# Decoder layer on eight cores: scalar_tensor_tensor for VectorE's SBUF operations, key inputs loaded first, new orders on every engine

## Chip, cores and metric

One Trainium2 chip, all eight cores, one launch. Each core computes two of the 16 sequences and nothing is exchanged between cores. The metric is device time in microseconds of the slowest core; lower is better.

## The reference, cut to what matters

One post-norm decoder layer on `x` (16 sequences, 112 rows, 256 features) with a context of 375 rows by 192 features:

```python
x = layernorm(x + self_attn(x))          # causal, one head of 256; inner residual + layernorm, then Wfc
x = layernorm(x + cross_attn(x, ctx))    # 16 heads of 16; scores clipped to +-10000; a NaN anywhere -> mean of V
x = layernorm(x + ffn(x))                # fp4_linear(silu(fp4_linear(x, Wg)) * fp4_linear(x, Wu), Wd)
# fp4_linear quantises both operands in blocks of 16: scale = max(max|block| / 6, 1e-12), nearest of 8 magnitudes
```

## The kernel before

Each engine's program is a list of small steps written out by hand in the order in which they run (PE L538 to L675, ACT L825 to L925, DVE L1155 to L1260, POOL L1373 to L1437, SP L215 to L277). Steps are joined by semaphores, and an engine that waits at a step holds all that stands behind it. `b` is one of the core's two sequences.

**Front.** SP issues all loads on one queue: `xT`, `wqk`, `wv`, `rows`, `x_nat`, `wfc`, then `columns`, `xwkv`, `cT` (the key inputs), `xwq`, `w_gate`, `xwo`. PE does nine warm-up matmuls (`WARM`), self-attention, then keys, values and queries of the cross-attention. Queries and keys are each split into three bf16 parts (`queries_high`, `queries_left`, `queries_middle`, `queries_least`, and the same of keys), and SP copies the parts into `qst[b]` and `kst[b]` (`stack_queries`, `stack_keys`, 12 DMAs for each sequence).

**Cross-attention.** For each of eight pairs of heads, PE writes scores (`scores(b, pair)`), and DVE takes the row maxima from PSUM (`maxima`, L1038). `shifts(b, halves)` (L1043 to L1055) clamps the maxima and splits them into three bf16 parts in five tiny operations on SBUF tiles `nmx` and `mparts`: two `tensor_scalar`, three `tensor_tensor`. It runs for half 0 and half 1 of sequence 0, and once for both halves of sequence 1. After it, PE recomputes the scores with keys on partitions (`scores_turned(b, n)`, n = 0 to 19: per group of four heads a shift, a floor and three key tiles), and ACT takes exponents (`weights(b, n)`, L769 to L785). `clip` (L1060) bounds four heads at a time, `heads_of` multiplies by the values, and `heads_out`, `turn_att`, `project_att`, `x2_moments`, `x2_normed` finish the block.

**Weights.** POOL quantises `w_gate`, `w_up`, `w_down` (w = 0, 1, 2) in quarters: `weight_grid`, `weight_add`, `weight_subtract`, `weight_out`, 48 instructions of `tensor_tensor` on SBUF. They need DVE's `scales_of(w, 0..3)` and ACT's `magnitude(w)` and `binade(w)`. POOL also computes 1/sqrt of each layernorm (`root`, L1293 and L1295).

**A check of all inputs for NaN** streams the other sequences through `scan` (`load_scan`, `scan_product`, 11 pieces).

**Tail.** `quantize_x`, gate and up products, SiLU, `hidden`, `quantize_hidden`, down product, `y_moments`, `y_normed`, and one output DMA for each sequence.

Of the kernel before, what the change touches and what calls it, by code (L numbers as in the profile page):

```python
# [19 lines left out]
HH = H // 2  # L20
# [29 lines left out]
WARM = 9  # L50
# [17 lines left out]
def decoder_layer(nc, x_own, xT_in, ctxT_in, scan_in, Wqk, Wv, Wfc, columns_in, rows_in, xWq, xWkv, xWo,  # L68
                  w_gate, w_up, w_down, out):
    ctx = ExitStack()  # L70
    with ctx:
# [12 lines left out]
        clampc, silu_table = sb("clampc", [KP, 1]), sb("silu_table", [KP, 1])  # L84
        mhalf, lowest = sb("mhalf", [128, NB]), sb("lowest", [128, 1])
# [129 lines left out]
        def _(sp):  # L215
            sp.dma_start(xT[:], xT_in).then_inc(qk_in, 16)
            sp.dma_start(wqk[:], Wqk).then_inc(qk_in, 16)
            sp.dma_start(wv[:], Wv).then_inc(v_in, 16)
            sp.dma_start(rows[:].rearrange("p r d -> p (r d)"), rows_in.partition_broadcast(N)).then_inc(x_in, 16)
            sp.dma_start(x_nat[:], x_own).then_inc(x_in, 16)  # L220
            sp.dma_start(wfc[:], Wfc).then_inc(late_in, 16)
            for to, of in ((columns, columns_in), (xwkv, xWkv), (cT_both, ctxT_in)):
                sp.dma_start(to[:], of).then_inc(keys_in, 16)  # L223
            sp.dma_start(xwq[:], xWq).then_inc(cross_in, 16)
            sp.dma_start(raw[0][:], w_gate).then_inc(ffn_in[0], 16)

# [5 lines left out]
            def stack_queries(b, part):  # L232
                sp.wait_ge((q_hi, q_mid, q_low)[part], (DK, 1, 1)[part] * (b + 1))
                for row in QUERY_ROWS[part]:
                    sp.dma_start(qst[b][row:row + HD], qparts[b][:, part]).then_inc(queries_stacked[b], 16)  # L235

# [11 lines left out]
            load_output_weight()  # L248
            stack_keys(0, 0)
            stack_keys(0, 1)  # L250
            load_weight(1, w_up)
# [4 lines left out]
            load_weight(2, w_down)  # L256
            stack_keys(1, 2)
            stack_keys(1, 0)
# [3 lines left out]
            stack_keys(1, 1)  # L262
            load_scan(0)
            load_scan(1)
# [15 lines left out]
        def _(pe):  # L280
# [234 lines left out]
            def up(b, u):  # L515
                half_product(bank[up_bank[b][u]], wguT[1], b, u).then_inc(up_ps, 1)
# [26 lines left out]
            self_values(0)  # L543
            self_scores(0)
            self_scores(1)
            self_values(1)
            turn_probabilities(0)
            self_product(0)
            turn_probabilities(1)
            keys(0, 0)  # L550
            keys(0, 1)
            turn_h(0)
            self_product(1)
            project_h(0)
            keys(1, 0)
            turn_h(1)
            turn_x1(0)
# [942 lines left out]
```

## Time and profile before

| | |
|---|---|
| median of 3 runs | 145.58 us (144.98 to 146.89) |
| the profiled execution, its device time | 145.79 us |
| span of its slowest core (core 5), on which all times below are taken | 143.9 us |
| spans of the eight cores | 136.8 to 143.9 us |
| busy: PE, DVE, ACT, POOL | 102.4, 103.1, 61.7, 63.1 us |

A row of a timeline gives start, duration, engine, line, operation, tiles written and read, and how many instructions were merged; in brackets the idle time before it and what ended it. Tile names stand without their buffer numbers, so `wt<-raw` is any of the weight buffers, and `vs` also holds the later `x2`. A long duration of an instruction includes time in which it had been started and could not go on.

### The profile page before, as it was taken

Reading aid. Unit: us, or ns where it says so; the run is one execution under the profiler, and the core shown is the slowest. Engines: PE = TensorE matmul, PEld = TensorE weight load, DVE = VectorE, ACT = ScalarE, POOL = GpSimd, SP = SyncE. Lnnn points to the kernel's source line nnn. Section 1 sums busy time; section 2 is a strip of 40 time slices with the busy share of each in tenths; the row PEclk is TensorE's granted clock in tenths of the full one; section 3 lists DMA queues with packets and bytes.
Section 4 is the critical chain, followed back from the end, with each engine's and each line's share of the span. In section 5 each row is a group of like instructions: output and inputs, shape, how many; then the busy total and the mean of one; then the engine's idle time right before and its main releaser. Section 6 shows DMA issues by size and latency. Waiting matters only on the chain.

```text
span 143.9 us, 1860 instructions; the slowest of 8 cores (136.8 to 143.9 us)
## 1 busy us (share of the span) xinstructions
PE 102.4 (71%) x639; PEld 66.8 (46%) x639; DVE 103.1 (72%) x164; ACT 61.7 (43%) x152; POOL 63.1 (44%) x94
## 2 busy tenths in 40 slices
PE   5498689949936999699740002999997599496760
PEld 2186354638622766556410001676575366264540
DVE  5812421869995999759999999922599826999941
ACT  3010543353378038688950001365874391534200
POOL 7103020264669995069999995000008102122222
PEclk9968955595985579779996555555999999999996
DMA  6799930599469989996676000000000000000011
GB/s 101 193 118 270 261 156 0 95 115 153 162 135 243 128 87 145 324 321 197 205 233 273 0 0 0 0 5 0 0 5 0 0 0 5 0 0 0 0 32 32
DMA packets 7224, 14.37 MB, mean 100 GB/s; under 512 B 2480, under 2 KB 4368, under 8 KB 7216
## 3 DMA queue, kind: packets, MB, share of 16 engines
q1 hardware_dynamic: 7216, 14.26, 43.6%
q8 instruction: 5, 0.08, 0.2%
q14 instruction: 3, 0.02, 0.1%
HBM read 11.04 MB, written 0.23 MB: 78 GB/s over the span
## 4 chain that ended last, share of the span: by engine, by line
DVE 38%; PE 34%; DMA 11%; SPq 5%; POOL 3%; issue 3%; ACT 3%; POOLq 0%; DVEq 0%; ACTq 0%
PE ps L282 32%; DVE mparts L1049 12%; DMA cT<-in_ctxT 9%; DVE nmx L1038 4%; DMA kst<-kparts 3%; DVE qparts L1024 2%; DVE fsc L941 2%; PE ps L285 2%; SPq L223 2%; POOL rstd L1295 2%; DVE raw L950 2%; DVE raw L947 1%; POOL rstd L1293 1%; DVE raw L949 1%; SPq L235 1%
## 5 line engine op out<-in xcount | busy, mean ns | idle before, releaser
L1049 DVE TENSOR_SCALAR mparts<-nmx 112x8 bf16<-112x8 f32 (+1 forms) x3 | 18.1, 6045 | 0.0
L1038 DVE TENSOR_REDUCE nmx<-ps 112x2 f32<-112x750 f32 x16 | 14.4, 934 | 4.3 <-PE ps L282 4.2
L784 ACT ACTIVATE prob<-ps 125x448 f32<-125x448 f32 x24 | 12.9, 543 | 6.2 <-PE ps L282 5.9
L282 PE MATMUL ps<-qst,kst 99*125 99x112 bf16 (+1 forms) x104 | 14.6, 269 | 0.8 <-ACT prob L784 0.3
L1293 POOL TENSOR_SCALAR rstd<-mv 112x1 f32<-112x1 f32 x4 | 2.1, 521 | 28.4 <-DVE mv L972 28.4
L1060 DVE SCALAR_TENSOR_TENSOR prob<-prob,floor_b 125x1344 f32<-125x1344 f32 x8 | 12.1, 1549 | 3.1 <-ACT prob L784 3.1
L282 PE MATMUL ps<-identb,mparts 112*3 112x112 bf16 x32 | 3.1, 231 | 15.5 <-DVE mparts L1055 15.4
L282 PEld LDWEIGHTS ps<-qst,kst 99*125 99x125 bf16 (+1 forms) x104 | 10.6, 163 | 6.7 <-issue 2.1
L282 PE MATMUL ps<-kst,qst 96*112 96x375 bf16 x32 | 9.8, 401 | 4.4 <-DMA kst<-kparts 2.9
L1321 POOL TENSOR_TENSOR wt<-raw,wsc 128x352 f32<-128x352 f32 x12 | 10.8, 932 | 4.1 <-DVE wsc L965 4.1
L680 ACT CAST qst<-ps 3x448 bf16<-3x448 f32 x8 | 4.0, 524 | 17.1 <-PE ps L282 17.0
L282 PE MATMUL ps<-cT,xwkv 96*128 96x375 f32 x16 | 9.6, 758 | 1.2 <-DMA cT<-in_ctxT 1.2
L282 PEld LDWEIGHTS ps<-identb,mparts 112*3 112x3 bf16 x32 | 1.7, 91 | 18.0 <-DVE mparts L1055 15.9
L1310 POOL TENSOR_TENSOR raw<-wt,wsc 128x352 f32<-128x352 f32 x12 | 9.2, 797 | 0.0
L282 PE MATMUL ps<-prob,vx 125*32 125x112 f32 x192 | 8.0, 312 | 1.4 <-DVE prob L1060 0.7
L282 PE MATMUL ps<-xwkv,cT 96*125 96x256 f32 x24 | 8.0, 501 | 0.0
L282 PEld LDWEIGHTS ps<-kst,qst 96*112 96x112 bf16 x32 | 3.7, 154 | 7.7 <-issue 4.4
L282 PEld LDWEIGHTS ps<-cT,xwkv 96*128 96x128 f32 x16 | 4.9, 324 | 4.4 <-issue 2.8
L282 PEld LDWEIGHTS ps<-xwkv,cT 96*125 96x125 f32 x24 | 6.2, 261 | 1.6
L282 PEld LDWEIGHTS ps<-prob,vx 125*32 125x32 f32 x192 | 5.6, 130 | 2.9 <-issue 1.4
L285 PE MATMUL ps<-ident,raw 128*128 128x128 f32 (+1 forms) x34 | 5.9, 296 | 1.1 <-ACT wuT L680 1.1
L282 PE MATMUL ps<-xT,wqk 128*128 128x224 f32 x16 | 5.0, 490 | 2.3 <-DMA wqk<-in_Wqk 2.3
(163 smaller groups left out, 243.1 us busy)
## 6 DMA issues: line engine op xcount, KB each, us to landing
scan<-in_scan SPq DMA_DIRECT2D x9, 500.5 KB, 5.0
kst<-kparts SPq DMA_DIRECT2D x12, 187.5 KB, 6.5
wqk<-in_scan SPq DMA_DIRECT2D x2, 500.5 KB, 6.1
raw<-in_w_gate SPq DMA_DIRECT2D x1, 704.0 KB, 11.9
raw<-in_w_up SPq DMA_DIRECT2D x1, 704.0 KB, 9.0
raw<-in_w_down SPq DMA_DIRECT2D x1, 704.0 KB, 6.3
qst<-qparts SPq DMA_DIRECT2D x12, 56.0 KB, 3.3
cT<-in_ctxT SPq DMA_DIRECT2D x1, 562.5 KB, 12.5
```

Source lines behind the costliest of these rows:

```text
L223: sp.dma_start(to[:], of).then_inc(keys_in, 16)
L282: return nc.tensor.matmul(o, l, r, start=start, stop=stop)
L285: return nc.tensor.transpose(o, i, idt)
L680: return nc.scalar.copy(o, i)
L784: nc.scalar.activation(prob[i][:, c, :], at[0:KP, 0:G * N], ACT.Exp, scale=SCALE, accum_out=wsum[b][:, KC * i + c:KC * i + c + 1]).then_in ...
L941: return nc.vector.tensor_reduce(sc_, blocks(src), X, ALU.max, apply_absolute_value=True)
L1038: nc.vector.tensor_reduce(nmx[b][:, half, 1, first:first + 2], ps[0:N, at * 512:(at + 2) * 512].rearrange("p (j k) -> p j k", j=2)[:, :, 0 ...
L1049: nc.vector.tensor_scalar(part[:, :, 0, :], neg[:, :, 1, :], CLAMP / SCALE, -CLAMP / SCALE, ALU.min, ALU.max).then_inc(shift_step, 1)
L1060: nc.vector.scalar_tensor_tensor(out=prob[i][:], in0=prob[i][:], scalar=1.0, in1=fl, op0=ALU.min, op1=ALU.max).then_inc(clip_ok[i], 1)
L1293: nc.gpsimd.tensor_scalar(rstd[:, b:b + 1], mean_var[:, b, 1:2], EPS, None, ALU.add).then_inc(root_step, 1)
L1310: return nc.gpsimd.tensor_tensor(blocks(to), blocks(grid), wide(scales, P), ALU.mult)
L1321: last = nc.gpsimd.tensor_tensor(blocks(wt0[w % 2][:, cols]), blocks(raw[w][:, cols]), wide(wsc[w][:, WBLK:][:, blks], 128), ALU.mult)
```

## The change

1. `nc.vector.tensor_scalar`, `tensor_tensor` and `tensor_copy` whose tensors all lie in SBUF become `scalar_tensor_tensor` in `quantize` (n = 1), `scales_of`, `normed`, `queries_least`, `shifts`, `find_nan`, `nan_mask`. Where there was no second tensor, a new constant tile `least` (three columns, set by three memsets) or the input itself is read as one. `queries_middle` no longer casts `qrest`: it computes the part from PSUM, by two operations with a bf16 output.
2. SP's loads go `xT`, `wqk`, then the key inputs, `wv`, `x_nat`, `rows`, `wfc`, `xwq`, `w_gate`, `w_up`. `w_down` is issued after the first two parts of keys of sequence 0 are stacked, and `xwo` after the first piece of the scan.
3. `WARM` is 18 in place of 9, and two single warm-up matmuls stand in the self-attention. `up` has waits of its own.
4. The orders of all five engines are written anew. Of what matters below: `values(1)` goes ahead of the first cross scores; `keys(0, 0)` goes ahead of `self_values(0)`; `scales_of` of all three weights (but for the last step) go ahead of `maxima(0, 0)`; `clip(0, 0)` and `clip(0, 1)` go between the maxima of sequence 1; `x2_moments(0)` goes behind the clips.

```diff
-                    return nc.vector.tensor_scalar(sc_, sc_, QMAX, 1e-12, ALU.mult, ALU.max)
+                    return nc.vector.scalar_tensor_tensor(out=sc_, in0=sc_, scalar=QMAX, in1=least[0:P, 0:1].broadcast_to([P, sc_.free_size()]), op0=ALU.mult, op1=ALU.max)
...
-                nc.vector.tensor_scalar(src[:, b, :], src[:, b, :], mv[:, b, 0:1], rstd[:, b:b + 1], ALU.subtract, ALU.mult).then_inc(done, 1)
+                nc.vector.scalar_tensor_tensor(out=src[:, b, :], in0=src[:, b, :], scalar=mv[:, b, 0:1], in1=rstd[:, b:b + 1].broadcast_to([N, D]),
+                                               op0=ALU.subtract, op1=ALU.mult).then_inc(done, 1)
...
+                low = least[0:N, 1:2].unsqueeze(2).broadcast_to([N, halves.stop - halves.start, HH])
-                nc.vector.tensor_scalar(neg[:, :, 0, :], neg[:, :, 1, :], CLAMP / SCALE, -CLAMP / SCALE, ALU.min, ALU.max).then_inc(shift_step, 1)
+                nc.vector.scalar_tensor_tensor(out=neg[:, :, 0, :], in0=neg[:, :, 1, :], scalar=CLAMP / SCALE, in1=low, op0=ALU.min, op1=ALU.max).then_inc(shift_step, 1)
-                nc.vector.tensor_scalar(part[:, :, 0, :], neg[:, :, 1, :], CLAMP / SCALE, -CLAMP / SCALE, ALU.min, ALU.max).then_inc(shift_step, 1)
+                nc.vector.scalar_tensor_tensor(out=part[:, :, 0, :], in0=neg[:, :, 1, :], scalar=CLAMP / SCALE, in1=low, op0=ALU.min, op1=ALU.max).then_inc(shift_step, 1)
-                nc.vector.tensor_tensor(neg[:, :, 2, :], neg[:, :, 0, :], part[:, :, 0, :], ALU.subtract).then_inc(shift_step, 1)
+                nc.vector.scalar_tensor_tensor(out=neg[:, :, 2, :], in0=neg[:, :, 0, :], scalar=1.0, in1=part[:, :, 0, :], op0=ALU.mult, op1=ALU.subtract).then_inc(shift_step, 1)
...
             def queries_middle(b):
-                dve.wait_ge(q_rest, DK * (b + 1))
-                nc.vector.tensor_copy(qparts[b][:, 1], qrest[:, :, seq_of(b)]).then_inc(q_mid, 1)
+                for m in range(DK):
+                    dve.wait_ge(q_hi, DK * b + m + 1)
+                    last = nc.vector.scalar_tensor_tensor(out=qparts[b][:, 1, m], in0=bank[2 * b + m][:, 0:N], scalar=bqT[:, m:m + 1], in1=qparts[b][:, 0, m],
+                                                          op0=ALU.add, op1=ALU.subtract)
+                last.then_inc(q_mid, 1)
...
+            load_self()
+            load_keys()
+            load_values_weight()
+            load_x()
+            load_projections()
+            load_weight(0, w_gate)
+            load_weight(1, w_up)
             stack_keys(0, 0)
             stack_keys(0, 1)
-            load_weight(1, w_up)
+            load_weight(2, w_down)
```

DVE's new order from the first layernorm to the end of the maxima:

```python
residual_h(0); normed(hs 0); keys_left(0, 1); inverse_sum(1); scales_of(0, 0); scales_of(0, 1)
residual_x1(0); residual_h(1); normed(x1s 0); scales_of(0, 2); scales_of(0, 3); normed(hs 1)
scales_of(1, 0); scales_of(1, 1); scales_of(1, 2); queries_middle(0); scales_of(1, 3)
residual_x1(1); queries_left(0); keys_left(1, 0); normed(x1s 1); queries_least(0); keys_left(1, 1)
scales_of(2, 0); scales_of(2, 1); scales_of(2, 2); queries_middle(1); queries_left(1); queries_least(1)
maxima(0, 0..3); shifts(0, half 0); maxima(0, 4); scales_of(2, 3); maxima(0, 5..7); shifts(0, half 1)
clip(0, 0); maxima(1, 0); maxima(1, 1); clip(0, 1); maxima(1, 2..7); shifts(1, both); clip(0, 2) ...
```

## Rows read from the trace of the kernel before

**Rows 1.** The page's costliest groups: line, operation, count | busy us, mean ns | idle.
```profile
L1049 DVE TENSOR_SCALAR mparts<-nmx 112x8 bf16<-112x8 f32 (+1 forms) x3 | 18.1, 6045 | 0.0
L1038 DVE TENSOR_REDUCE nmx<-ps 112x2 f32<-112x750 f32 x16 | 14.4, 934 | 4.3 <-PE ps L282 4.2
```

**Rows 2.** Timeline of DVE around the last shifts: start us, us, engine, line.
```profile
70.78 0.73 DVE L1047 TENSOR_SCALAR nmx<-nmx 112x16 f32<-112x16 f32 x1
71.43 17.00 DVE L1049 TENSOR_SCALAR mparts<-nmx 112x16 bf16<-112x16 f32 x1
88.76 0.17 DVE L1055 TENSOR_TENSOR mparts<-nmx,mparts 112x16 bf16<-112x16 f32 x1
```

**Rows 3.** Timeline of POOL in the same stretch, first and last of 20 instructions.
```profile
71.45 1.28 POOL L1365 TENSOR_TENSOR vs<-x1s,rows 112x512 f32<-112x512 f32 x1
...
83.91 4.49 POOL L1310 TENSOR_TENSOR raw<-wt,wsc 128x352 f32<-128x352 f32 x6
```

**Rows 4.** Line L1047 alone, on core 0: min/median/max ns.
```profile
L1047 DVE TENSOR_SCALAR nmx<-nmx x3: 172/985/16935, 44.7 to 68.3; 112x8 f32<-112x8 f32 x2, 112x16 f32<-112x16 f32 x1
```

**Rows 5.** Timeline of DVE: the first maxima, first and last of the first shifts.
```profile
45.06 3.69 DVE L1038 TENSOR_REDUCE nmx<-ps 112x2 f32<-112x750 f32 x4 [1.64 <-PE ps L282]
48.79 0.33 DVE L1047 TENSOR_SCALAR nmx<-nmx 112x8 f32<-112x8 f32 x1
...
51.80 0.85 DVE L1055 TENSOR_TENSOR mparts<-nmx,mparts 112x8 bf16<-112x8 f32 x1
```

**Rows 6.** Lines L950 and L1060 alone: min/median/max ns, first and last start.
```profile
L950 DVE SCALAR_TENSOR_TENSOR raw<-wt,raw x4: 524/526/989, 127.4 to 134.4; 112x352 f32<-112x352 f32 x4
L1060 DVE SCALAR_TENSOR_TENSOR prob<-prob,floor_b x8: 1528/1551/1560, 65.0 to 109.0; 125x1344 f32<-125x1344 f32 x8
```

**Rows 7.** Timeline of POOL: the weights' first, after its idle stretch, beside a clip.
```profile
34.03 0.78 POOL L1321 TENSOR_TENSOR wt<-raw,wsc 128x352 f32<-128x352 f32 x1 [2.97 <-DVE wsc L965]
62.30 0.94 POOL L1329 TENSOR_TENSOR wt<-wuT,wt 128x352 f32<-128x352 f32 x1 [6.47 <-ACT wuT L693]
64.67 2.49 POOL L1321 TENSOR_TENSOR wt<-raw,wsc 128x352 f32<-128x352 f32 x1
```

**Rows 8.** The chain that ended last, in order of time, up to the first scores.
```profile
5.93 12.52 DMA cT<-in_ctxT
...
35.45 2.85 DVE qparts L1024
...
40.16 3.93 DMA kst<-kparts
```

**Rows 9.** Timeline of the DMA issues of SP, and the DMA view's time to landing.
```profile
25.55 3.39 SPq L230 DMA_DIRECT2D kst<-kparts  x5
28.98 0.59 SPq L238 DMA_DIRECT2D raw<-in_w_up  x1
raw<-in_w_gate SPq DMA_DIRECT2D x1, 704.0 KB, 11.9
raw<-in_w_up SPq DMA_DIRECT2D x1, 704.0 KB, 9.0
```

**Rows 10.** Windows: stretch, us, busy of the engines, granted clock, DMA share, GB/s.
```profile
89.00:101.00 12.00, 12.00 (x118) 7.66 (x119) 5.90 (x4) 6.20 (x16) 0.00 (x0) 0.53 0.01 1
101.00:109.00 8.00, 7.16 (x96) 5.01 (x96) 6.22 (x14) 6.63 (x21) 1.23 (x1) 1.00 0.01 2
```

**Rows 11.** Timeline of ACT: sequence 1's tenth and eleventh weights, and its last.
```profile
101.32 0.96 ACT L680 CAST qst<-ps 3x448 bf16<-3x448 f32 x2
...
108.04 0.54 ACT L784 ACTIVATE prob<-ps 125x448 f32<-125x448 f32 x1
```

**Rows 12.** Timeline of DVE in the tail: x2_moments(1).
```profile
118.26 0.42 DVE L1102 TENSOR_TENSOR vs<-ps,vs 112x256 f32<-112x256 f32 x1 [1.34 <-PE ps L282]
```

**Rows 13.** Groups of DVE instructions by form: 256 elements, old and new kind.
```profile
L976 DVE TENSOR_SCALAR vs<-vs,mv,rstd 112x256 f32<-112x256 f32 x4 | 1.7, 414 | 3.3 <-POOL rstd L1295 3.3
L947 DVE SCALAR_TENSOR_TENSOR kparts<-vs,fsc 112x256 f32<-112x256 f32 x2 | 0.8, 424 | 0.1
```

More of the change, by code:

```diff
@@ L215, in _ @@
         def _(sp):
[L216 to L225, printed above, removed]
             def stack_keys(b, part):
@@ L542, in _ @@
             self_keys(1)
-            self_values(0)
+            keep_warm(1, bank[7])
             self_scores(0)
             self_scores(1)
-            self_values(1)
[L547 to L552, printed above, removed]
+            keys(0, 0)
+            self_values(0)
+            turn_probabilities(0)
+            keep_warm(1, bank[7])
+            self_product(0)
+            keys(0, 1)
+            keys(1, 0)
+            turn_h(0)
+            turn_probabilities(1)
+            self_values(1)
+            project_h(0)
             self_product(1)
-            project_h(0)
-            keys(1, 0)
+            keys(1, 1)
+            turn_x1(0)
+            queries(0)
             turn_h(1)
-            turn_x1(0)
             project_h(1)
-            queries(0)
-            keys(1, 1)
             values(0)
@@ L563, in _ @@
             queries(1)
+            values(1)
             scores(0, 0)
@@ L566, in _ @@
             scores(0, 2)
+            mean()
             scores(0, 3)
-            values(1)
             scores(0, 4)
@@ L878, in _ @@
             weights(0, 19)
+            binade(2)
             weights(1, 0)
@@ L960, in scales_of @@
                     if n == 1:
-                        nc.vector.tensor_scalar(scales, scales, QMAX, 1e-12, ALU.mult, ALU.max).then_inc(w_step[w], 1)
+                        nc.vector.scalar_tensor_tensor(out=scales, in0=scales, scalar=QMAX, in1=least[:, 0:1].broadcast_to([128, WBLK]), op0=ALU.mult, op1=ALU.max).then_inc(w_step[w], 1)
                     elif n == 2:
@@ L1187, in _ @@
             scales_of(1, 2)
+            queries_middle(0)
             scales_of(1, 3)
+            residual_x1(1)
+            queries_left(0)
+            keys_left(1, 0)
+            normed(x1s, mv_x, rstd_x, 1, x1root_ok, x1_ok)
+            queries_least(0)
+            keys_left(1, 1)
+            scales_of(2, 0)
+            scales_of(2, 1)
+            scales_of(2, 2)
+            queries_middle(1)
             queries_left(1)
-            queries_middle(1)
+            queries_least(1)
             maxima(0, 0)
@@ L1202, in _ @@
             shifts(0, slice(1, 1 + 1))
-            scales_of(2, 1)
+            clip(0, 0)
             maxima(1, 0)
-            scales_of(2, 2)
-            scales_of(2, 3)
             maxima(1, 1)
+            clip(0, 1)
             maxima(1, 2)
-            clip(0, 0)
             maxima(1, 3)
@@ L1219, in _ @@
             clip(1, 0)
+            clip(1, 1)
             heads_out(0)
@@ L1222, in _ @@
             find_nan(0)
+            clip(1, 2)
             nan_mask(0)
             replace_nan(0)
-            clip(1, 1)
-            x2_moments(0)
-            clip(1, 2)
             clip(1, 3)
             find_nan(1)
+            x2_moments(0)
+            nan_mask(1)
+            heads_out(1)
             x2_normed(0)
             quantize_x(0, 0, 1, 2, 3)
+            replace_nan(1)
             quantize_x(0, 6, 7)
-            heads_out(1)
-            nan_mask(1)
-            replace_nan(1)
             x2_moments(1)
```

271 lines of the change are left out of this document (140 added, 131 removed).

## The prediction, made before the changed kernel was run

> **What bounds the kernel now.** I began with the page. Its list of costliest groups is headed by something that should cost nothing: three `tensor_scalar` on tiles of 8 or 16 columns (L1049 in `shifts`), 6045 ns each on average, 18.1 us in all, with no idle time before them [rows 1]. An instruction of that width takes 0.17 us elsewhere [rows 2]. The chain that ended last says whether that matters, and the timeline of DVE shows where. The one call is that of sequence 1: it starts at 71.43, lasts 17.00 us, and the shifts end at 88.93 [rows 2]. The timeline of POOL over the same stretch shows 20 weight instructions back to back from 71.45 to 88.40 [rows 3]. So DVE's instruction stood until POOL's queue ran dry, 0.03 us later. It is no accident of this core: on core 0 it is the instruction one line up, L1047, that stood for 16.9 us [rows 4], and each of the eight cores has one such stall of about 17 us, on L1047 (cores 0, 1, 3, 6) or on L1049 (2, 4, 5, 7). Nothing covers it. Sequence 0's exponents are over soon after it begins, and PE and ACT then wait for the shifts; the page's slices show both nearly empty there.
>
> Ahead of the stall, the chain in order of time goes from the landing of `cT` at 18.45 through the keys and the first layernorms to the cast of `queries_middle(0)`, 2.85 us long, and to the last copy into `kst`, which lands at 44.1 [rows 8]. The first maxima start at 45.06 [rows 5]. Behind the stall, PE works at a granted clock of 0.53 from 89 to 101 and of 1.00 from 101 on [rows 10]; that is, the idle stretch is followed by twelve microseconds at about the lower of its two levels. The last 35 us are a serial chain of DVE, PE and POOL steps.
>
> **What a `scalar_tensor_tensor` waits for beside a busy POOL.** This decides the case, and the trace has rows. Operations with two SBUF tensors, the form to which all become, met a working POOL many times. In the first shifts the five operations took 48.79 to 52.65 = 3.86 us, and the three `tensor_tensor` among them 0.85 to 0.96 each where 0.17 is their own time [rows 5, 2]: each waited for one POOL instruction (0.78 to 0.94) and then went. `scalar_tensor_tensor` itself: the longest L950 took 0.99 in place of 0.52, and no clip (L1060) over 1.56 [rows 6]. There it was POOL that stood: an instruction of 0.78 took 2.49 beside a clip [rows 7]. So a two-tensor operation waits for at most one POOL instruction, and POOL for at most one of it. Only `tensor_scalar` and the cast stood behind a whole run of POOL instructions. A `tensor_scalar` needn't (0.33 in row 48.79, [rows 5]), but it can.
>
> The Trainium skill (SBUF — State Buffer, Who interferes with whom) says that whichever of the two engines starts first holds the shared port pair for its whole instruction and that the other is blocked until then, and it counts a DVE operation with two SBUF inputs among those that contend with a GpSimd operation that reads. The rows on L1051 to L1055 agree. For L1049 the rule by itself would give a stall of one POOL instruction, at most 1.28 us, so the change would save hardly 1 us there; the measured 17.00 decides.
>
> **The change part by part**, on core 5, against its span of 143.9.
>
> *Waits in DVE's operations.* The durations themselves hardly change: 256 elements take 414 ns as `tensor_scalar`, 424 as `scalar_tensor_tensor` [rows 13]. The eight `normed` cost 0.1 us together; I count nothing. (The Trainium skill, VectorE: DVE Perf Modes, The perf-mode tier table, gives `tensor_scalar` on fp32 in SBUF twice the rate, which this would give up; by it the eight would cost about 1 us more. The two rows show no such rate here.)
>
> *Front: the first maxima, before at 45.06.* The key inputs are 951 of 1687 KB then ahead of them in the queue, where 2643 KB were; `cT` lands at about 12 in place of 18.45 [rows 8], and PE does its keys between the steps of self-attention. I walked the steps: `turn_h(0)` at about 19, first cross queries' parts at 29 to 33 in place of 38.3 and later, because `queries_middle` reads PSUM and cannot stand as the cast did (2.85). The copies would allow scores at 38. What is late next is `scales_of(2, 0)`, which now stands ahead of all maxima and waits for `w_down`. `w_gate` landed at 20.6, `w_up` behind it now at about 24.5. Before, five copies of keys and then `w_up` took from 25.55 to 38.0, 12.4 us [rows 9]; the same amount, with `w_down`, now ends at 24.5 + 12.4 = 37. Then 1.6 + 0.2 + 0.7 for the scales and 1.6 for the rest of the queries: 41.3. Gain 3.8; bounds 0 (copies crowded by three weights) and 7 (the walk by copies alone).
>
> *From the first maxima to the end of the last shifts, before 88.93 - 45.06 = 43.9.* DVE's work now is 16 maxima at 0.92 = 14.8 [rows 5], three shifts, two clips at 1.55 = 3.1 [rows 6], 0.2 of scales, and idle time for PE as before, 4.3 - 1.6 = 2.7 [rows 1, 5]. The shifts cost 5 x 0.17 = 0.9 beside an idle POOL and 3.86 beside a busy one. POOL's stream is some 8 us earlier than at 34.03 and its wait of 6.47 is gone, as `binade(1)` is moved ahead [rows 7]: without holds it would end at 88.4 - 8 - 6.5 = 74, and holds by clips (1.7 each, [rows 7]) take it to about 80. So it is busy in all three, and I take 11.6. Sum 32.4, gain 11.5; with idle POOL it would be up to 9 more. `values(1)`, which PE did between two maxima, is now behind the wait for the copies.
>
> *Sequence 1's exponents, before 88.93 to 108.6 = 19.7.* The second ten of twenty took 101.32 to 108.58 = 7.3 at clock 1.00, the first ten 12.4 at 0.53 [rows 10, 11]. Without the idle stretch both should go at 7.3, with 0.6 to start and 0.5 for a copy of heads: 15.7, gain 3.9; bound below 0, should the clock be low anyway.
>
> *Tail: from the last exponent to `x2_moments(1)`, before 118.26 - 108.6 = 9.7* [rows 12]. Now the last clip 1.55, heads 0.8, copy 0.55, turn 0.6, `heads_out` 0.7, turn and copy 1.1, `replace_nan(1)` behind four steps of `quantize_x(0)` to 6.6, projection 1.0: 7.7. Gain 1.9; bounds -1 and 3. From there on the steps and orders are the same.
>
> *Costing nothing:* three memsets on DVE before 6 us, when it waits for PE; nine more warm-up matmuls, since `wqk` lands at 7.5 and they end by about 7; `xwo` behind the scan's first piece, needed only at `project_att(0)`; `up`'s waits, met by `gate`'s. POOL's roots no longer meet clips, inside the tail's term.
>
> **Sum:** 143.9 - 3.8 - 11.5 - 3.9 - 1.9 = 122.8. The profiled execution took 145.79 around a span of 143.9, so 1.9 more: 124.7. That execution lies 0.2 over the median of 145.58. Ends of all bounds together: 111 and 137.
>
> **Rivals.**
>
> *Two-tensor operations stand as long as the others (the other side).* Place: `shifts(0, half 0)` at 45. If its first operation stood until POOL's stream ends at 74, there would follow 12 maxima (11.0), two shifts (1.7), clips 3.1, idle 2.7, scales 0.2: shifts end at 93, 4 later than 88.93, and the clock term falls away. 143.9 + 4 - 1.9 + 1.9 = 147.9, slower than before. It decides once an operation stands for more than some 23 us in all. For it: they contend at all. Against it: every row of the two-tensor kind, on eight cores, is within one POOL instruction [rows 5, 6].
>
> *POOL becomes late, as clips now hold it.* `w_up` must be ready when PE turns it, at about 41.3 + 32.4 + 15.7 + 3.5 = 93; POOL ends near 80. Each microsecond past 93 would cost one; to lose all the gain it would take 34 us of holds, over twenty clips. Unlikely: near 126 if it is felt at all; I count it in the forecast.
>
> *POOL has gaps or gives way more often.* Shifts at 0.9: 124.7 - 9 = 116. For it: `tensor_scalar` L1047 took only 0.33 beside a busy POOL, and POOL depends on ACT, which may be late.
>
> *The front gives nothing and the clock stays low.* The queue carries three weights ahead of the last copies, and PE is busier. 124.7 + 3.8 + 3.9 = 132.4. For it: the page's slices show low clocks in the busy stretch before the stall too.
>
> **How the numbers follow.** Forecast 0.67 (its own range 119 to 130), low case 0.14, high case 0.14, standing two-tensor operations 0.04, a mishap unforeseen 0.01. The range reaches from the low case to the high one, 116 to 132: 0.8. A difference of 2% (142.7, 148.5) is about what can be told from no change. Faster: the first three, 0.95. The rival at 147.9 lies on the bound, half same and half slower; with the rest 0.03 and 0.02.
>
> **What would show each step.** No DVE operation longer than its own time plus 0.95; L1049 near 0.17 to 0.97. POOL instructions of 2 to 2.5 us beside clips. First maxima near 41, with `scales_of(2, 0)` started just before by a landing of `w_down`. Shifts of sequence 1 over near 74, the last exponent near 89, `x2_moments(1)` near 97. No idle stretch of PE over 3 us after 40, and a granted clock above 0.9 in sequence 1's exponents. The prediction is wrong if a `scalar_tensor_tensor` stands beside a run of POOL instructions, if DVE waits for PE much longer than 2.7 us between maxima, or if PE waits for the weights.

## The result, and the profile after

The changed kernel takes 134.37 us (median of 4 runs, 133.2 to 141.02) where the kernel before takes 145.66 beside it: a ratio of 0.919, with an interval of 0.906 to 0.932. The prediction was 124.7 with a range of 116 to 132. The direction is right, the size is not: of the 20.9 us forecast, 11.3 came. Times are medians of all runs and ratios are taken from the fast ones alone, since in some executions several cores run at a lower granted clock and take some us more; in the two batches e11 to e14 and e15 to e18 the kernels with the new orders did so in most runs (e17, which is e10 once more, took 130.81 in place of 126.74), so these times are compared only within a batch.

The profiled execution took 134.03 us, and its slowest core, core 1, has a span of 132.2. Some of the page's groups, as in [rows 1] (line, operation, count | busy us, mean ns | idle):

```profile
L1062 DVE TENSOR_REDUCE nmx<-ps 112x2 f32<-112x750 f32 x16 | 14.5, 932 | 6.0 <-PE ps L297 5.8
L1085 DVE SCALAR_TENSOR_TENSOR prob<-prob,floor_b 125x1344 f32<-125x1344 f32 x8 | 14.6, 1835 | 3.0 <-ACT prob L803 3.0
...
L1358 POOL TENSOR_TENSOR wt<-wdT,wt 128x352 f32<-128x352 f32 x4 | 6.9, 1735 | 12.0 <-ACT wdT L712 12.0
...
L995 DVE SCALAR_TENSOR_TENSOR x1s<-x1s,mv_x,rstd_x 112x256 f32<-112x256 f32 x2 | 8.3, 4129 | 0.0
```

The three shifts that led the list are gone from it. But a group of two `normed` on L995 has a mean of 4129 ns where such an operation takes 0.48 us. DVE's timeline on core 1 shows one of the two (start us, us, engine, line):

```profile
31.49 0.60 DVE L1033 SCALAR_TENSOR_TENSOR krest<-ps,columns,kparts 128x375 f32<-128x375 f32 x1
32.10 7.78 DVE L995 SCALAR_TENSOR_TENSOR x1s<-x1s,mv_x,rstd_x 112x256 f32<-112x256 f32 x1
39.80 0.38 DVE L1052 SCALAR_TENSOR_TENSOR qparts<-hT,qparts 128x224 bf16<-128x224 f32 x1
```

and POOL's timeline over the same stretch shows what ran meanwhile:

```profile
31.50 0.57 POOL L1324 TENSOR_TENSOR rstd_x<-rstd_x,mhalf 112x1 f32<-112x1 f32 x1
32.04 1.81 POOL L1358 TENSOR_TENSOR wt<-wt 128x352 f32<-128x352 f32 x2
33.81 1.52 POOL L1350 TENSOR_TENSOR wt<-raw,wsc 128x352 f32<-128x352 f32 x2
35.29 1.80 POOL L1358 TENSOR_TENSOR wt<-wt 128x352 f32<-128x352 f32 x2
37.06 0.92 POOL L1363 TENSOR_TENSOR wt<-wt 128x352 f32<-128x352 f32 x1
37.94 0.78 POOL L1350 TENSOR_TENSOR wt<-raw,wsc 128x352 f32<-128x352 f32 x1
38.68 0.92 POOL L1363 TENSOR_TENSOR wt<-wt 128x352 f32<-128x352 f32 x1
```

This is the picture of [rows 2, 3], with other names: a DVE operation comes up beside a run of nine POOL instructions and ends 0.28 us after the last of them. All eight cores have it, 7.77 or 7.78 us each. It is a `scalar_tensor_tensor` with two SBUF tensors, `normed(x1s, 1)`. Everything behind it in DVE's queue (`queries_least(0)`, the last keys, the scales, the queries of sequence 1) comes 7.3 us late. PE waits too, for its next step is `turn_x1(1)`, and `queries(1)` and `values(1)` stand between it and the first scores:

```profile
39.94 0.64 PE L300 MATMUL ps<-ident,x1s 112*128 112x112 f32 x2 [5.22 <-DVE x1s L995]
```

The first maxima start at 46.90 to 48.36 on all cores, where they started at 37.60 to 45.06 before. Core 5, on which the forecast was made, had the latest front of all; on the other cores the change made it later by 5.8 us or more.

By stage, on core 1 (columns as in [rows 10]):

```profile
47.00:76.00 29.00, 24.49 (x174) 16.21 (x172) 24.22 (x35) 18.42 (x43) 14.13 (x15) 0.65 0.72 165
76.00:96.00 20.00, 15.89 (x226) 9.82 (x220) 16.57 (x17) 14.71 (x38) 19.04 (x15) 0.99 0.40 110
96.00:105.00 9.00, 7.95 (x48) 5.92 (x49) 5.51 (x18) 3.10 (x7) 2.70 (x5) 0.50 0.00 0
```

| stage | before, core 5 | after, core 1 | difference | forecast |
|---|---|---|---|---|
| start to first maxima | 45.06 | 47.07 | +2.0 | -3.8 |
| to the end of the last shifts | 43.9 | 29.0 | -14.9 | -11.5 |
| to the last exponent | 19.7 | 15.7 | -4.0 | -3.9 |
| to `x2_moments(1)` | 9.7 | 13.5 | +3.8 | -1.9 |
| to the end of the span | 25.6 | 27.0 | +1.3 | 0 |

The gain is in the second and third rows; two stages expected to gain have lost. In the tail, the last clip shows a part of why:

```profile
92.25 1.61 DVE L1122 COPY_PREDICATED attT<-nanmask,vmeanT 128x112 f32<-128x112 int32 x2
93.77 2.14 DVE L1085 SCALAR_TENSOR_TENSOR prob<-prob,floor_b 125x1344 f32<-125x1344 f32 x1
...
105.23 0.42 DVE L1128 TENSOR_TENSOR vs<-ps,vs 112x256 f32<-112x256 f32 x1 [1.60 <-PE ps L297]
```

The last exponent ends at 91.74 and the last clip at 95.91, 4.2 later, where it was 1.9 before: POOL's weights, which I had ended at 80, end at 99.37 and share these microseconds. Then PE runs at a granted clock of 0.50 from 95.9 to 105.2, the lower of its levels, after a busy stretch at 0.99. Core 4 goes through the same steps at 1.00. The windows from the last clip to `x2_moments(1)`, core 1 and then core 4:

```profile
95.90:105.20 9.30, 8.19 (x49) 6.16 (x50) 5.61 (x19) 3.10 (x7) 2.80 (x5) 0.50 0.00 0
94.80:101.70 6.90, 4.98 (x50) 3.66 (x51) 6.01 (x20) 3.09 (x7) 2.47 (x5) 1.00 0.00 0
```

So the clock costs core 1 some 2.4 us there.

### The profile page after: what moved, and what is told of

Read it like the earlier page. It is cut to its first block, busy times and chain, and to the rows that moved or that the text cites. A ratio compares the mean times of both kernels' runs of the same rounds, so it can differ in the third digit from the quotient of the medians.

```text
span 132.2 us, 1893 instructions; the slowest of 8 cores (130.2 to 132.2 us)
## 1 busy us (share of the span) xinstructions
PE 103.4 (78%) x650; PEld 68.5 (52%) x650; DVE 101.2 (77%) x169; ACT 61.8 (47%) x152; POOL 68.0 (51%) x94
## 4 chain that ended last, share of the span: by engine, by line
PE 55%; DVE 33%; ACT 5%; issue 3%; POOL 1%; POOLq 0%; DVEq 0%
PE ps L297 48%; PE ps L300 7%; DVE x1s L995 6%; DVE prob L1085 3%; DVE nmx L1062 2%; DVE mparts L1080 2%; DVE flag L1106 1%; DVE wsc L976 1%; DVE raw L969 1%; DVE nmx L1076 1%; ACT wuT L699 1%; DVE raw L1151 1%; DVE fsc L960 1%; DVE raw L966 1%; DVE krest L1033 1%
## 5 line engine op out<-in xcount | busy, mean ns | idle before, releaser
L1085 DVE SCALAR_TENSOR_TENSOR prob<-prob,floor_b 125x1344 f32<-125x1344 f32 x8 | 14.6, 1835 | 3.0 <-ACT prob L803 3.0
L297 PEld LDWEIGHTS ps<-qst,kst 99*125 99x125 bf16 (+1 forms) x104 | 11.5, 168 | 7.5 <-ACT prob L803 2.0
L1358 POOL TENSOR_TENSOR wt<-wdT,wt 128x352 f32<-128x352 f32 x4 | 6.9, 1735 | 12.0 <-ACT wdT L712 12.0
L1339 POOL TENSOR_TENSOR raw<-wt,wsc 128x352 f32<-128x352 f32 x12 | 12.0, 1022 | 0.0
L300 PE MATMUL ps<-ident,raw 128*128 128x128 f32 (+1 forms) x34 | 8.3, 389 | 0.9 <-ACT wuT L699 0.9
L297 PE MATMUL ps<-warm 128*128 128x512 bf16 x20 | 7.5, 541 | 1.4 <-DVE warm L1181 1.4
L995 DVE SCALAR_TENSOR_TENSOR x1s<-x1s,mv_x,rstd_x 112x256 f32<-112x256 f32 x2 | 8.3, 4129 | 0.0
L300 PEld LDWEIGHTS ps<-ident,raw 128*128 128x128 f32 (+1 forms) x34 | 6.1, 202 | 2.9 <-issue 2.6
L1339 POOL TENSOR_TENSOR wt<-raw,fsc 112x352 f32<-112x352 f32 x3 | 2.8, 929 | 9.1 <-DVE raw L969 9.1
L297 PE MATMUL ps<-scan,warm 128*128 128x501 bf16 (+1 forms) x18 | 6.4, 440 | 0.0
L297 PE MATMUL ps<-wuT,xqT 128*112 128x352 f32 x16 | 5.5, 463 | 1.0 <-ACT wdT L699 1.0
```

The costliest lines, as they stand in the source:

```text
L297: return nc.tensor.matmul(o, l, r, start=start, stop=stop)
L300: return nc.tensor.transpose(o, i, idt)
L995: nc.vector.scalar_tensor_tensor(out=src[:, b, :], in0=src[:, b, :], scalar=mv[:, b, 0:1], in1=rstd[:, b:b + 1].broadcast_to([N, D]), op0= ...
L1085: nc.vector.scalar_tensor_tensor(out=prob[i][:], in0=prob[i][:], scalar=1.0, in1=fl, op0=ALU.min, op1=ALU.max).then_inc(clip_ok[i], 1)
L1339: return nc.gpsimd.tensor_tensor(blocks(to), blocks(grid), wide(scales, P), ALU.mult)
L1358: nc.gpsimd.tensor_tensor(wt0[w % 2][:, cols], magnitudes[w][:, cols], wt0[w % 2][:, cols], ALU.add).then_inc(pool_added[w], 1)
```

## The experiments

Theory P says that something in the new form makes `normed(x1s, 1)` stand (its per-partition scalar, or its kind). Theory O says that orders alone decide, and kinds give nothing. To stand means here that an operation lasts through several POOL instructions in place of one at most.

**e1: the same operation without its per-partition scalar.** `normed` of `x1s` becomes two operations, each with a broadcast tensor and a constant:

```
-  scalar_tensor_tensor(src, src, scalar=mv[:, b, 0:1], in1=rstd.broadcast, subtract, mult)
+  scalar_tensor_tensor(src, src, scalar=1.0, in1=mv.broadcast, mult, subtract)
+  scalar_tensor_tensor(src, src, scalar=1.0, in1=rstd.broadcast, mult, mult)
```

> The changed kernel, with the two normed of x1s alone written as two scalar_tensor_tensor each, whose scalars are constants and whose second tensor is the mean, then rstd. In the changed kernel normed(x1s, 1) stands 7.78 us beside a run of nine POOL instructions. Theory P (it is the per-partition scalar read from SBUF: an operation with one can't get in between two POOL instructions, one with a constant can): each of the two takes at most 0.48 + 0.95, the pair under 2.9 us, scores start 5 us earlier and the time falls by 3 to 5 us from 134.4, to 129.4 to 131.4. Theory Q (any scalar_tensor_tensor can stand like that, by the moment at which it starts): the first of the two stands some 7 us, and the time is 134 to 136.

Measured: 138.37 us, ratio 0.943 (0.929 to 0.956). Line L996 alone (min/median/max ns):

```profile
L996 DVE SCALAR_TENSOR_TENSOR x1s<-x1s,mv_x x2: 417/4098/7780, 23.3 to 32.7; 112x256 f32<-112x256 f32 x2
```

The first of the two stands 7.8 us all the same, on all cores. The scalar operand is not the cause. The time lies 2 us above what was expected; each sequence has one operation and one wait more, and the rest I haven't traced.

**e2: `normed` in its old kind,** everything else as changed:

```
-  nc.vector.scalar_tensor_tensor(... scalar=mv[:, b, 0:1], in1=rstd.broadcast ...)
+  nc.vector.tensor_scalar(src, src, mv[:, b, 0:1], rstd[:, b:b + 1], ALU.subtract, ALU.mult)
```

> The changed kernel with normed written as tensor_scalar again, as before. Theory P, and theory Q as well: normed(x1s, 1) still stands to the end of POOL's run, 7 to 8 us, and the time is within 1 us of 134.4: as an operation on this line the new kind brought nothing. If it gets in between instead, the new kind itself did the harm here, and the time falls by 3 to 5 us.

Measured: 133.97 us, ratio 0.926 (0.916 to 0.936), and the `tensor_scalar` stands 7.64 to 7.66 us on all cores:

```profile
L995 DVE TENSOR_SCALAR x1s<-x1s,mv_x,rstd_x x2: 405/4027/7649, 24.0 to 31.9; 112x256 f32<-112x256 f32 x2
```

Either kind stands at this place.

**e3: the kernel before, with the shifts alone in the new kind.** Only `shifts` is taken from the changed kernel:

```
-  nc.vector.tensor_scalar(neg[...0], neg[...1], CLAMP / SCALE, -CLAMP / SCALE, ALU.min, ALU.max)
+  nc.vector.scalar_tensor_tensor(out=neg[...0], in0=neg[...1], scalar=CLAMP / SCALE, in1=least.broadcast, op0=ALU.min, op1=ALU.max)
```

> The kernel before with the five operations of shifts alone written as scalar_tensor_tensor (constant scalars); everything else as before. Theories P and S (the whole gain of the change is the 17 us stall): no operation of the last shifts over 1.3 us, the five together 1 to 5 us in place of 18; the time falls by 12 to 16 us from 145.7, to 130 to 134, as low as the changed kernel or lower. Theory Q: one of the five stands as long as the old one did, and the time is 143 to 147. Theory O (the new orders carry a good part of the gain): 136 to 140.

Measured: 145.51 us, ratio 0.995 (0.981 to 1.009): no gain. On six cores a shift stands 16.9 to 17.0 us, now as a `scalar_tensor_tensor`; on core 1:

```profile
L1049 DVE SCALAR_TENSOR_TENSOR nmx<-nmx,least x3: 168/670/16924, 44.3 to 67.7; 112x8 f32<-112x8 f32 x2, 112x16 f32<-112x16 f32 x1
```

On cores 4 and 5 no shift stood, and in the profiled execution their spans were 133.7 and 130.5 us where the other six took 137.5 to 145.9, though their granted clock was lower (0.74 and 0.73 against 0.81 to 0.87): a first measure of what a stand costs. This is the direct test of the change's first part, and of the sentence on which my forecast rested: that a two-tensor operation waits for at most one POOL instruction. It falls.

**e4: all the new orders with the old kinds.**

```
 DVE's and POOL's orders, loads and waits of the changed kernel;
-  scalar_tensor_tensor in normed, shifts, scales, flags
+  tensor_scalar, tensor_tensor as before
 queries_middle (from PSUM, without the cast) and queries_least as changed
```

> The changed kernel with all its orders, loads and waits, but with the old kinds of operation (tensor_scalar, tensor_tensor) in quantize, scales_of, normed, shifts, find_nan and nan_mask; queries_middle keeps its new form, which the order needs. Theory O (the gain lies in the orders, the kind of operation gives nothing, as shifts in the new kind alone still stood 17 us): normed(x1s, 1) stands 7.65 us as it does in either kind, nothing else stands over 1.3 us, and the time is 133 to 136. Theory K (the kinds carry the gain): an old operation of the shifts stands 5 us or more beside POOL, and the time is 139 or more.

Measured: 132.89 us, ratio 0.919 (0.912 to 0.926), that of the full change to three digits. `normed(x1s, 1)` stands 7.64 us here too. So theory O: the gain lies in the new orders, with the loads, the warm-up matmuls and the queries' new form that went with them and were not tested apart; the kinds of the other operations have no part in it that can be told from nothing (0.912 to 0.926 against 0.906 to 0.932).

**e5: POOL lets DVE by.** The changed kernel, with one wait in POOL's queue, so that its run starts only when `normed(x1s, 1)` is done:

```
             x1_root(1)
+            pool.wait_ge(x1_ok, NB)
             weight_add(0, 0)
```

> The changed kernel with one more wait on POOL: weight_add(0, 0) waits until both x1s are normed, so that the run of POOL instructions starts behind normed(x1s, 1). All theories: normed(x1s, 1) takes 0.48; POOL loses about 0.5 us. If the 7.3 us are what the front gave back, first maxima start near 41 (mean over cores) in place of 47 to 48, and the time falls by 4 to 6 us, to 128.5 to 130.5. Rival R (the copies into kst and qst, crowded by three weights, are late anyway): maxima start at 44 or later and the time falls by under 3 us.

Measured: 129.85 us, ratio 0.883 (0.870 to 0.897). L995 takes its own time:

```profile
L995 DVE SCALAR_TENSOR_TENSOR x1s<-x1s,mv_x,rstd_x x2: 479/481/483, 23.5 to 32.5; 112x256 f32<-112x256 f32 x2
```

First maxima start at 38.02 to 39.97 and no DVE operation is held up by more than 1.1 us. The stand of 7.3 us at 32 costs the changed kernel some 5 to 6 us of its end: the ratio goes from 0.919 to 0.883, and with the old kinds, e4 and e10 below, the time goes from 132.89 to 126.74 in one batch. (The medians, 134.37 and 129.85, show 4.5; two of the four runs of e5 took 127.2 and 128.1, two 131.6 and 131.8.) Without the stand the time lies inside the range that was forecast, and the front is even earlier than the 41.3 that I had.

**e8: the kernel before, with one POOL instruction moved.**

```
             weight_out(0, 3)
+            residual()
             weight_add(1, 0)
...
-            residual()
             weight_add(2, 0)
```

> The kernel before with one POOL instruction moved: residual() goes from between weight_subtract(1, 0) and weight_add(2, 0), where the 17 us stall of the shifts began on every core, to behind weight_out(0, 3), where POOL then waited 6.5 us for ACT. Nothing else is changed. Theory M (a stall is started by the moment at which DVE's operation meets POOL's residual, and then lasts to the end of POOL's run; whether it happens hangs on the order): no operation stands over 1.3 us in the last shifts, and the time falls by 11 to 16 us, to 130 to 135. Theory N (the last shifts meet POOL's run at any rate and stand until it ends): still 15 to 17 us on the same lines, and 143 to 146.

Measured: 133.88 us, ratio 0.924 (0.915 to 0.933). One line gives the gain of the whole change. Why can be read on core 3, DVE first, then POOL:

```profile
66.16 0.75 DVE L1047 TENSOR_SCALAR nmx<-nmx 112x16 f32<-112x16 f32 x1
66.83 0.16 DVE L1049 TENSOR_SCALAR mparts<-nmx 112x16 bf16<-112x16 f32 x1
...
80.31 8.92 DVE L1096 COPY_PREDICATED attT<-nanmask,vmeanT 128x112 f32<-128x112 int32 x2
```

```profile
65.94 0.94 POOL L1334 TENSOR_TENSOR wt<-wuT,wt 128x352 f32<-128x352 f32 x1
67.56 9.14 POOL L1329 TENSOR_TENSOR wt<-wdT,wt 128x352 f32<-128x352 f32 x4 [0.68 <-ACT wdT L693]
```

Behind `weight_subtract(1, 0)` POOL has nothing to do until ACT delivers `wdT`, and the shifts go through this gap at 0.16 to 0.18 us each. `residual()` used to fill that gap and bridge two runs of POOL into one of 29 instructions, from 62.30 [rows 7] to 88.40; the shift stood through its last 20. The stand is then not gone altogether: on five of eight cores a predicated copy, a third kind of operation, stands 7.9 to 8.7 us, from 80.3 to 82.2 on.

**e9 and e10: the wait of e5, with ACT's `binade(2)` put ahead of `gate_up_kept(0, 2)`; and the wait of e5 with the old kinds.**

```
e9, ACT:  -  gate_up_kept(0, 2); weights(0, 16) ... weights(0, 19); binade(2)
          +  binade(2); gate_up_kept(0, 2); weights(0, 16) ... weights(0, 19)
e10:      e4, and  +  pool.wait_ge(x1_ok, NB)  ahead of weight_add(0, 0)
```

> The changed kernel with the wait of the run before (weight_add(0, 0) behind both normed x1s) and with ACT's binade(2) moved ahead of gate_up_kept(0, 2), four exponents earlier. In the changed kernel POOL stands idle for 12 us until binade(2) is done, and does w_down's rest beside the clips of sequence 1, which then take up to 2.36 us. Theory L (POOL's lateness costs in sequence 1's stretch): POOL ends 4 us earlier, the time falls a further 1 to 3 us from 129.9, to 127 to 129. Theory H (hidden): within 1 us of 129.9.

> The orders alone (old kinds of operation, as in the first kernel of this call) with the wait of POOL on both normed x1s. Theory O: normed(x1s, 1) takes 0.4, and the time is within 1.5 us of 129.9, that of the same wait with the new kinds. Theory K: an operation of the old kinds stands 3 us or more elsewhere, and the time is 133 or more.

Measured: 126.87 us, ratio 0.875 (0.864 to 0.886), and 126.74, ratio 0.874 (0.864 to 0.884). With the old kinds, one wait takes 6.2 us off (132.89 for e4 in the same batch), and on no core does a DVE operation behind 32 us wait for over one POOL instruction. e9, with the new kinds, is as fast as e10, with the old ones.

e9 shows one thing more. Its POOL is back at work at 66.1 to 67.8, in place of 68.0 to 71.8 in e5, and on all eight cores the last shifts come up beside the second instruction of its run. None stands. Core 5, DVE and then POOL:

```profile
69.11 0.56 DVE L1072 SCALAR_TENSOR_TENSOR nmx<-nmx,least 112x16 f32<-112x16 f32 x1
69.59 0.82 DVE L1074 SCALAR_TENSOR_TENSOR mparts<-nmx,least 112x16 bf16<-112x16 f32 x1
```

```profile
67.80 1.83 POOL L1358 TENSOR_TENSOR wt<-wdT,wt 128x352 f32<-128x352 f32 x2 [8.15 <-ACT wdT L712]
69.58 0.80 POOL L1339 TENSOR_TENSOR raw<-wt,wsc 128x352 f32<-128x352 f32 x1
```

The five shifts take 1.9 to 4.0 us there, where they take 0.77 beside the idle POOL of the changed kernel; e14 and e18 below show the same with the old kinds, on all cores.

**e11 and e12: does the moment decide, or the operation?** In all stands of 7 us and more so far DVE's operation had come up within 0.1 us of a POOL instruction's start. I suspected the moment.

```
changed:  keys_left(1, 0); normed(x1s, 1); queries_least(0); keys_left(1, 1)
e11:      keys_left(1, 0); queries_least(0); normed(x1s, 1); keys_left(1, 1)
e12:      keys_left(1, 0); keys_left(1, 1); normed(x1s, 1); queries_least(0)
```

> The changed kernel with two neighbours in VectorE's order exchanged: queries_least(0) ahead of normed(x1s, 1), so that the 0.38 us operation is the one that comes up 0.06 us after the start of GpSimd's first weight_add(0, 0). Theory 'the moment' (whatever operation on SBUF alone comes up in the first 0.1 us of that instruction stands until GpSimd's run of nine instructions is through): queries_least lasts 7.5 to 7.8 us on all eight cores, normed(x1s, 1) behind it its own 0.48 or at most one GpSimd instruction more, the first maxima start at 46.9 to 48.3 as in the changed kernel, time 133 to 135. Rival 'the operation' (something in normed(x1s, 1) itself, its 256 fp32 columns or its tile, makes it stand): queries_least waits for one GpSimd instruction at most (1.3 us in all), and normed(x1s, 1) behind it either stands for 6 to 7 us (134) or, shifted off, goes (129 to 130).

> The changed kernel with keys_left(1, 1), 0.60 us and reading PSUM, ahead of normed(x1s, 1), which so comes up about 0.6 us into weight_add(0, 0) in place of 0.06. The order of GpSimd is untouched. Theory 'the moment': normed(x1s, 1) waits for the end of one GpSimd instruction, 0.8 to 1.0 us with its own 0.48, and nothing stands for more; first maxima at 38 to 41; time 128 to 131, as with the wait put into GpSimd's queue. Rival 'the run' (an SBUF operation that meets the run of nine instructions anywhere stands to its end): normed(x1s, 1) lasts 7.0 to 7.3 us and ends at 39.9 as before; time 133 to 135.

Measured: e11 139.94 us and e12 139.83, with 145.72 for the kernel before in the same batch. In e11, `queries_least(0)` takes the stand, 7.84 us on all cores, having come up 0.5 us into POOL's root, the instruction ahead of the run of nine; `normed` behind it takes 0.48:

```profile
L1052 DVE SCALAR_TENSOR_TENSOR qparts<-hT,qparts x2: 1032/4437/7842, 32.3 to 45.0; 128x224 bf16<-128x224 f32 x2
```

In e12 `normed` came up 0.48 us into the first POOL instruction of the run (0.70 on core 4), not 0.06, and stood on seven cores. On core 7 the keys had come 0.4 us later, `normed` came up beside the second instruction, and got in after one. Cores 0 and 7:

```profile
33.42 7.36 DVE L995 SCALAR_TENSOR_TENSOR x1s<-x1s,mv_x,rstd_x 112x256 f32<-112x256 f32 x1
```

```profile
32.73 1.15 DVE L995 SCALAR_TENSOR_TENSOR x1s<-x1s,mv_x,rstd_x 112x256 f32<-112x256 f32 x1
```

My theory of the first 0.1 us falls: at this place an operation that comes up beside the root or the instruction behind it stands to the run's end, at whatever point of it.

**e13: the same in the kernel before.** The last maxima are done twice, into a spare tile first, so that the shifts come 0.85 us later:

```
+                if (b, pair) == (1, 7):
+                    nc.vector.tensor_reduce(spare[:], <the same banks>, X, ALU.max, negate=True)
```

> The kernel before with the last of sequence 1's maxima done twice (into a spare tile the first time), which adds 0.85 us of VectorE's time ahead of the last shifts and nothing else; GpSimd's order with residual() in its place is untouched. Theory 'the moment': the shifts come up late in residual() or behind it, no longer at its start, so on the cores where the first of them met its first 0.1 us (0, 1, 3, 6) nothing stands for 17 us; whether the second one on the others (2, 4, 5, 7), which came up at residual()'s start after waiting out the instruction ahead, now meets another start is open. If no core stands, 133 to 136 with the added 0.85; if some cores still stand, 145 to 147 with these cores alone over 140 in their spans. Rival 'the run' (the long queue of GpSimd is enough): all eight cores stand 15 to 17 us and the time is 145.5 to 147.

Measured: 147.39 us beside 145.72. On seven cores a shift stands 16.1 to 17.0 us, having come up 0.17 to 0.93 us into `residual()`, or at its start. Core 2, DVE and then POOL:

```profile
64.14 16.80 DVE L1051 TENSOR_SCALAR nmx<-nmx 112x16 f32<-112x16 f32 x1
```

```profile
63.06 0.93 POOL L1338 TENSOR_TENSOR wt<-wuT,wt 128x352 f32<-128x352 f32 x1
63.97 1.28 POOL L1369 TENSOR_TENSOR vs<-x1s,rows 112x512 f32<-112x512 f32 x1
```

On core 1 the shifts missed `residual()`, came up beside the instruction behind it, the first after a gap of 0.1 us in POOL's queue, and each waited for one POOL instruction or for none. That core's span was 131.4 us, those of the others 136.7 to 148.4.

**e15 and e16: is it the POOL instruction that opens the run?**

```
e15, changed:  weight_grid(1, 1), weight_grid(1, 2) ahead of weight_add(0, 0), weight_add(0, 1)
e16, before:   weight_add(2, 0) ahead of residual()
```

> The changed kernel with GpSimd's run behind x1_root(1) opened by weight_grid(1, 1) and weight_grid(1, 2) (0.78 us each) in place of weight_add(0, 0) and (0, 1). Theory 'the place' (the run that follows the root in GpSimd's queue keeps VectorE out, whatever opens it): normed(x1s, 1) on L995 still stands 7 to 8 us on all cores, to the end of the same run. Theory 'the instruction' (it is weight_add(0, 0) that keeps it out): L995 lasts 1.3 us at most and the first maxima start at 38 to 41.

> The kernel before with weight_add(2, 0) ahead of residual() in GpSimd's order, one exchange. VectorE's last shifts come up where they did, now beside weight_add(2, 0) first. Theory 'the place': one of the shifts still stands, 15 to 17 us, beside weight_add(2, 0), on most cores; time 144 to 147. Theory 'the instruction' (residual() itself keeps VectorE out): beside weight_add(2, 0) a shift waits for one GpSimd instruction, and the one that then comes up beside residual() stands 15 to 16 us; cores on which the shifts are through by then have no stand. Theory 'meeting': no core stands, 132 to 136.

Measured, in two runs each: e15 137.74 us and e16 141.80, beside 144.13 for the kernel before. In e15 `normed(x1s, 1)` stands 7.77 or 7.78 us on all eight cores, beside a run that `weight_grid` now opens: the instruction has no part in it. In e16 none of the three theories held: the shifts each wait for one POOL instruction at most, as POOL waits 0.68 us for `wdT` here too, and then the fourth clip behind them stands on every core, for 15.1 to 16.6 us. Core 2, DVE and then POOL:

```profile
65.04 0.98 DVE L1049 TENSOR_SCALAR mparts<-nmx 112x16 bf16<-112x16 f32 x1
66.06 0.17 DVE L1051 TENSOR_TENSOR nmx<-nmx,mparts 112x16 f32<-112x16 f32 x1
...
74.20 15.06 DVE L1060 SCALAR_TENSOR_TENSOR prob<-prob,floor_b 125x1344 f32<-125x1344 f32 x1 [3.27 <-ACT prob L784]
```

```profile
66.67 5.07 POOL L1329 TENSOR_TENSOR wt<-wdT,wt 128x352 f32<-128x352 f32 x1 [0.68 <-ACT wdT L693]
71.70 1.27 POOL L1365 TENSOR_TENSOR vs<-x1s,rows 112x512 f32<-112x512 f32 x1
72.94 2.74 POOL L1329 TENSOR_TENSOR wt<-wdT,wt 128x352 f32<-128x352 f32 x3
...
83.33 4.52 POOL L1310 TENSOR_TENSOR raw<-wt,wsc 128x352 f32<-128x352 f32 x6
```

So even a clip, 1528 to 1560 ns in every case before [rows 6], stands a whole run out if it comes up in the wrong one. The time is near that of the kernel before, though no shift stands: the stand has moved. It also goes the other way: from 66.67 one POOL instruction of 0.93 us took 5.07 beside three clips in a row.

**e14, e17 and e18: is POOL's idle time in the middle worth anything?** After the change POOL sits idle for 12.0 us until ACT has `wdT` (the page's L1358 above). e14 and e18 are e10 with e9's `binade(2)`; e17 is e10 again, beside e18.

> All the new orders with the old kinds of operation, GpSimd's wait for x1_ok ahead of weight_add(0, 0), and ScalarE's binade(2) ahead of gate_up_kept(0, 2). Without the last it ran at 126.74. If GpSimd's idle time in the middle of the kernel costs anything at the end, 125.5 to 126.5; theory 'GpSimd is hidden there': 126.3 to 127.2, the same.

> All new orders, old kinds of operation, and GpSimd's wait for x1_ok ahead of weight_add(0, 0), once more, beside the same with ScalarE's binade(2) earlier: 126 to 127.5 and no stand over 1.4 us behind 32 us on any core.

> As the one before it, with ScalarE's binade(2) ahead of gate_up_kept(0, 2). If GpSimd's idle 12 us in the middle are hidden, within 0.5 us of it; if they cost something at the end, 1 us below it.

Measured: e14 130.92 us beside 145.72. e17 130.81, ratio 0.909 (0.902 to 0.916), and e18 130.83, ratio 0.908 (0.901 to 0.915). The two are equal, but not for want of an effect. On the six cores with a clock near 0.75, e18's last clip ends 1.6 to 1.8 us after the last exponent, where e17's ends 2.1 to 3.0 after it; and its last shifts, which meet POOL at work, take 1.9 to 3.7 us where e17's take 0.76. What the earlier `binade(2)` gives in one place it costs in the other. Of all that was tried, the new orders with one wait are best, with either kind (e9, e10).

## Why the prediction was wrong, point by point

**The step that failed** is "So a two-tensor operation waits for at most one POOL instruction". It was drawn from rows in which such operations met POOL and went on after one [rows 5, 6]. Those rows are true, but they show other places, not another kind. In its place the runs show that either kind can stand through a whole run: `normed(x1s, 1)` 7.78 us as `scalar_tensor_tensor` and 7.65 as `tensor_scalar` (e2, e4), a shift 17 us in either kind (e3). Both kinds also pass, in the same kernels. I read as a property of the operation what was one of the place. The hint was in [rows 5] too, where a `tensor_scalar` took 0.33 beside a busy POOL; I noted it and did not follow it.

**The front, forecast at -3.8, gave +2.0.** On core 1 the first maxima came at 47.07 in place of 41.3. The loads came earlier than my walk had them: `cT` landed at 10.3 in place of 12, and `w_down`, which I had as the last thing late, at 30.8 in place of 37. With POOL's wait (e5, e10) the first maxima start at 38.0 to 41.1. The stand of 7.3 us at 32 took this away, and more: from then on `scales_of(2, 0)` and PE's `turn_x1(1)` waited for it, not for `w_down`.

**To the end of the last shifts, forecast at -11.5, gave -14.9.** The 17 us stand is indeed gone, but not for the reason given, as it is gone in e4 with the old kinds too. The three shifts took 2.1, 4.2 and 0.8 us, 7.1 in all where I had 11.6: POOL was idle from 64.96 to 76.96, waiting for `wdT`, and the last shifts fell into that gap. This was my rival "POOL has gaps", right in this place alone. The gap is why they took 0.8 and not up to 4; that nothing stood there isn't owed to it, for in e9, e14 and e18 the same shifts meet POOL at work and none stands. Why the new place is free of a stand is open, so this gain, as far as my reasoning went, was luck.

**Sequence 1's exponents, forecast at 15.7, took 15.7,** at a granted clock of 0.99.

**The tail, forecast at 7.7, took 13.5.** Two sizes were off. The weights were not over at 80 but at 99.37, and the last clip ended 4.2 us after the exponents where I had 1.55: 2.6 more. From there to `x2_moments(1)` it took 9.3 where I had 6.1: 3.2 more. Of these the clock of 0.50 accounts for some 2.4 (core 4 took 6.9 at 1.00); I had counted on 1.00, as in [rows 10]. The rest of it, 0.8, is open.

**The last stage, forecast at 0, cost 1.3 more.** "From there on the steps and orders are the same" doesn't hold. `turn_down(0)`, `turn_x2(0)` and `gate(0, 0)`, which PE did ahead of `project_att(1)`, now stand behind it, and the stage has 84 matmuls and 18.8 us of busy PE in place of 74 and 16.7. That this is the 1.3 us is likely, not shown.

**The sum,** against my 122.8: 122.8 + 5.8 (front) - 3.4 (middle) + 5.8 (tail) + 1.3 (last stage) = 132.3, and the span is 132.2. Small slips in my working change nothing: the bytes ahead of the keys were 2647 KB, not 2643; the front's terms behind 37 end at 41.1, not 41.3, and the tail's at 7.6, not 7.7; and the upper end of all bounds, 137, doesn't follow from them (135 with the clock's term at 0).

**The rivals.** "Two-tensor operations stand as long as the others", at 0.04, is what happened, though beside a run of nine instructions at 32 and not at 45: my price for it, 147.9, was that of another place. The new orders decide what is beside what, and I should have walked POOL's new queue for every SBUF operation of DVE, not only for the shifts. A two-engine walk would have shown `normed(x1s, 1)` released by POOL's own root and so coming up just as the run behind that root begins; that it stands there, only the runs could show.

The Trainium skill (SBUF — State Buffer, Who interferes with whom) has the engine that comes second blocked until the first has finished its instruction. The waits of 0.6 to 1.2 us agree; 7.78 us through nine instructions and 17.00 through 20 do not, and the measurement decides.

**What stays open** is why a waiting DVE operation gets in between two POOL instructions in some stretches and at none of the 9 or 20 that pass in others. Shown not to decide it alone: the kind of operation (e1 to e4, e11), the moment within the POOL instruction (e12, e13), the instruction that opens the run (e15). Nor does the place in the run. In the kernel before, the stand began beside the tenth instruction of a run (beside the ninth where L1049 stood), and in the changed kernel beside the first one behind the root; the shifts of e9, e14 and e18 came up beside the second and passed. Cores 4 and 5 of e3, core 7 of e12 and core 1 of e13 passed where the other cores stood. All that the stands share is that each lasted until POOL had nothing more to do, or had to wait.

## What to carry to other kernels

A DVE operation on SBUF alone can stand beside a run of POOL instructions until the run ends, whatever its kind; look for it in the groups by a mean far over what the shortest of the same form takes, and cure it in the order, by a gap in POOL's queue (a wait on the operation's own semaphore) where the operation comes up. Then look again: in e8 and e16 the stand came back at another operation. When all orders change, walk both queues together for each such operation, above all for one that POOL itself releases. Try the smallest edit first: here one moved instruction gave the whole gain, and the rewriting of kinds gave none.

## What the runs showed of the hardware

- Stands of 7.2 to 8.7 us and 15 to 17 us, for `tensor_scalar`, `scalar_tensor_tensor` and predicated copies alike, ending within 0.3 us of the last POOL instruction of a run (a clip 1.4 us after it, its own time being 1.5).
- At other places the same operations wait for one POOL instruction: the last shifts of e9 take up to 0.99 us each beside a POOL at work.
- POOL can be the one kept out: 0.93 us of work took 5.07 beside three clips in a row.
- The new form of `normed`, with a per-partition scalar and a broadcast tensor, takes 0.48 us where `tensor_scalar` takes 0.41; [rows 13] had 0.424 for another operand.
- PE's granted clock stood at 0.50 on core 1 for 9 us right behind a stretch of 20 us at 0.99, and at 1.00 on core 4 in the same steps: 49 matmuls took 8.2 us, and 50 took 5.0.
